# Two reorderings of TensorE's instructions in a twelve-stage kernel: local attention's scores ahead of the turning, first attention's chunks behind it

### What is the reference?

```python
# first attention: 4 sequences of 512 tokens, 16 heads of width 64
raw_attn = jnp.einsum('bshe,bthe->bsth', Q, K * inv_sqrt_d)
attn = jax.nn.softmax(raw_attn, axis=2)
A = jnp.einsum('bsth,bthe->bshe', attn, V).reshape(n, s, NUM_HEADS * VALUE_WIDTH)
A = jax.nn.gelu(A, approximate=False)
P = A @ Wpost
return X + P

# local attention: 8 heads of width 64, blocks of 64 queries that see their own and the previous block
sim = jnp.einsum('bhwid,bhwjd->bhwij', bq, bk)
mask = (i < j) | (i > j + WINDOW) | (j == -1)
sim = jnp.where(mask, -jnp.finfo(sim.dtype).max, sim)
attn = jax.nn.softmax(sim, axis=-1)
out = jnp.einsum('bhwij,bhwjd->bhwid', attn, bv)
```

### What was edited?

In the first attention the chunk of a step is issued right behind the turning, and the values product, which was one quarter in each step, is issued as two quarters in each odd step, behind the chunk. In local attention the scores of block u + 3 are issued ahead of the turning of block u, not behind it. The instructions themselves and the lists of the other engines are the same.

```diff
@@ -671,11 +671,12 @@
         if s + 2 < STEPS0:
             scores(s + 2)
         turn(s)
-        if u:
-            values(u - 1, j)
         c = s % (BATCH * KTILES)
         if pair + 1 < PAIRS0 and c < CHUNKS0:
             make(pair + 1, c)
+        if u and j % 2:
+            values(u - 1, j - 1)
+            values(u - 1, j)
     for j in range(KTILES):
         values(STEPS0 // KTILES - 1, j)
     for g in range(GROUPS):
@@ -2199,9 +2200,9 @@
         for u in range(DEEP):
             scores(u)
         for u in range(RUNS):
-            turn_probs(u)
             if u + DEEP < RUNS:
                 scores(u + DEEP)
+            turn_probs(u)
             if u:
                 values(u - 1)
             if u % 2 and u > 1:
```

### Where does the old version spend its time?

How to read it: one execution, slowest core, us unless ns; L and a number is a source line. 1 busy time by engine, 2 the same in 40 slices (tenths; PEclk the granted TensorE clock), 3 DMA queues, 4 the chain that set the end, 5 groups by cost and what they waited for, 6 DMA issues and landing times.

```text
span 3959.5 us, 53435 instructions
## 1 busy us (share of the span) xinstructions
PE 3036.1 (77%) x17760; PEld 1907.7 (48%) x17760; DVE 2231.6 (56%) x6100; ACT 1538.6 (39%) x3901; POOL 267.3 (7%) x416
## 2 busy tenths in 40 slices
PE   4699999557777769997778776463639289899699
PEld 4444445535645644444565564461439234444344
DVE  1376765257658655766766764237424455566545
ACT  2466666235535523554544552111102012355222
POOL 2100000110000000000000000321030300111000
PEclk7899999789989988998999997787759589899699
DMA  4200000430100100001010011451027135000044
GB/s 147 90 1 1 1 1 1 130 93 6 31 26 4 33 16 0 1 1 35 12 25 26 12 25 57 151 151 54 25 77 216 28 82 122 11 1 1 4 103 111
DMA packets 98560, 189.39 MB, mean 48 GB/s; under 512 B 14976, under 2 KB 61184, under 8 KB 93696
## 3 DMA queue, kind: packets, MB, share of 16 engines
q1 hardware_dynamic: 89824, 168.76, 15.4%
q0 software_dynamic: 7424, 16.86, 1.4%
q10 hardware_dynamic: 1056, 0.52, 0.0%
HBM read 148.53 MB, written 20.53 MB: 43 GB/s over the span
## 4 chain that ended last, share of the span: by engine, by line
PE 60%; DVE 21%; issue 4%; POOL 4%; DMA 4%; ACT 3%; DVEq 2%; SPq 0%; POOLq 0%; ACTq 0%
PE ps L1588 6%; PE ps L936 5%; PE ps L1331 4%; PE ps L633 3%; PE ps L645 3%; PE ps L950 3%; PE ps L2162 3%; PE ps L658 3%; PE ps L964 3%; PE ps L1599 3%; DVE arena L2435 2%; POOL slots_in L333 2%; POOL arena L339 2%; PE ps L2230 2%; DVE arena L2445 2%
## 5 line engine op out<-in xcount | busy, mean ns | idle before, releaser
L950 PE MATMUL ps<-arena 32*128 32x512 f32 (+3 forms) x1024 | 330.3, 586 | 9.9 <-ACT arena L1068 9.7
L936 PE MATMUL ps<-arena 32*128 32x512 f32 (+3 forms) x1024 | 328.4, 595 | 10.0 <-DVE arena L1119 4.8
L1068 ACT ACTIVATE arena<-ps 128x512 f32<-128x512 f32 (+3 forms) x384 | 199.2, 549 | 275.8 <-DVE ps L1155 139.1
L1588 PE MATMUL ps<-xT,arena 128*128 128x512 f32 x544 | 257.9, 598 | 1.4 <-ACT arena L233 1.4
L2435 DVE CUSTOM_DVE_ANT_0 arena<-ps,arena 128x128 f32<-128x128 f32 x512 | 118.1, 287 | 198.7 <-PE ps L2162 198.4
L763 DVE TENSOR_REDUCE arena<-ps 128x2 f32<-128x1024 f32 x128 | 156.8, 1225 | 124.8 <-PE ps L633 124.5
L2137 PE MATMUL ps<-ident,arena 128*128 128x128 f32 x1024 | 144.3, 299 | 87.5 <-DVE arena L2419 82.4
L2303 ACT ACTIVATE arena<-arena 128x128 f32<-128x128 f32 x512 | 197.5, 388 | 5.0 <-DVE arena L2435 5.0
L936 PEld LDWEIGHTS ps<-arena 32*128 32x128 f32 x1024 | 146.6, 198 | 106.6 <-DVE arena L1122 61.3
L2137 PEld LDWEIGHTS ps<-ident,arena 128*128 128x128 f32 x1024 | 131.6, 208 | 134.0 <-DVE arena L2419 133.8
L2127 PE MATMUL ps<-arena,xT 128*128 128x512 f32 x384 | 179.1, 607 | 10.4 <-DMA arena<-in_lf_scales 7.7
(11 more groups left out here) (303 smaller groups left out, 6540.9 us busy)
## 6 DMA issues: line engine op xcount, KB each, us to landing
arena<-in_l_w SPq DMA_DIRECT2D x80, 512.0 KB, 4.2
arena<-gates_dram SPq DMA_DIRECT2D x64, 512.0 KB, 6.6
arena<-in_l_w SPq DMA_DIRECT2D x48, 514.0 KB, 4.6
arena<-arena SPq DMA_DIRECT2D x128, 128.0 KB, 2.3
arena<-slots_in SPq DMA_DIRECT2D x32, 256.0 KB, 3.0
arena<-in_l_w SPq DMA_DIRECT2D x34, 192.0 KB, 2.4
slots_out<-arena SPq DMA_DIRECT2D x20, 260.0 KB, 5.6
slots_in<-arena POOLq DMA_DIRECT2D x16, 256.0 KB, 10.9
```

The lines of the kernel that those rows point to most:

```text
L936: pe.matmul(k.ps[:, MAX_BANKS[mm % len(MAX_BANKS)], 0:cols], b["q"][group(j), g, bt * SEQ + t * P:bt * SEQ + (t + 1) * P], b["k"][group(j) ...
L950: o = pe.matmul(k.ps[:, bank, first:SEQ], b["k"][group(j), g, bt * SEQ + t * P:bt * SEQ + (t + 1) * P], b["q2"][group(j), it % 2, first:SE ...
L1068: a.activation(to[:, first:SEQ], k.ps[:, bank, first:SEQ], ACT.Exp).then_inc(k.sem("fa_exp"), 1)
L1588: o = pe.matmul(k.ps[:, 4 + 2 * (step % 2) + half, :], weights(step)[:, half * P:(half + 1) * P], k.xT[:, g * GROUP:(g + 1) * GROUP], star ...
```

### How long did it take before?

| | kernel before |
|---|---|
| median of three runs | 3970.22 us (3959.37 to 3976.15) |
| profiled execution, its own time | 3961.28 us |
| span of its profile | 3959.5 us |
| busy: PE, PEld, DVE, ACT, POOL | 3036.1, 1907.7, 2231.6, 1538.6, 267.3 us |
| chain that ended last | PE 60%, DVE 21%, issue 4%, POOL 4%, DMA 4%, ACT 3% |
| mean granted TensorE clock | 0.879 of full speed |
| scores of local attention (L2162), idle of VectorE before L2435 | 198.4 us, 120 times |
| first attention, steps | 164 to 654 us of the span |
| local attention, first scores of the first layer to the last scores of the fourth | 962.3 to 2356.4 us, in four stretches of about 121 us |

### What was expected?

The prediction took TensorE to bound local attention after the change, at 3.0 us a unit against VectorE's 2.64. Its terms, 3970 - 115 - 5, gave 3850 us; it forecast 3848 us, range 3820 to 3888.

### Did it help?

New time over old: 0.9617, so faster.

The changed kernel takes 3815.72 us (median of four runs, 3807.22 to 3822.66) against 3967.38 us for the kernel before (now with a fourth run): a ratio of 0.9617, 95% interval 0.9592 to 0.9642, or 152 us less. The profiled execution took 3810.09 us, with a span of 3808.3 us.

The account below looks back on a forecast made before the run.

Parts of the forecast that it names:

- The mechanism: Local attention: normalize, turn, score and maxima form one chain; scores issued first cut it, and TensorE then bounds the stage.
- The step that failed first: Local attention's four layers: TensorE's 1.07 us wait a unit goes, 124 us at most, taken as 115 us gained.
- The sum: Whole kernel: 3970 us, less 115 for local attention, less 5 for the first attention, gives 3850 us.
- the reduction by 9 us: Local attention: 115 us taken, not 124, since turning still waits for normalizing where no output projection lies between.
- The step that failed second: First attention: TensorE is busy without a break while chunks are made, so order moves little; together about 5 us gained.
- 10 us gained: First attention, steps with chunks: chunks follow turnings of the same full-array shape and values come in one group; estimated 10 us.
- 11 us lost: First attention, steps without chunks: an even step without values may expose half a microsecond for 22 pairs, 11 us.
- the other outcome that the prediction named: Whole kernel: paired values uncover VectorE's chain in the first attention, local attention gains nothing; 4030 us, slower given 0.03.
- Local attention's loop: Local attention, in the 4030 us case: VectorE's loop closes again through the copies, so the local layers gain nothing.

### Why was the prediction right in its direction and too small in its size?

The forecast was 3848 us, with a range of 3820 to 3888; the kernel takes 3815.72.

**The mechanism held.** The prediction said that in local attention normalizing, turning, scores and maxima formed one chain only because TensorE's list had the scores behind the turning, and that with the scores first TensorE would set the unit. The main cause of the gain is this cut chain. With local attention's reordering alone the kernel became 145 us faster of the whole change's 152. Doubling local attention's values products, about 110 us of TensorE work, cost 12 us in the kernel before, where it fell into TensorE's wait, and 105 us in the changed kernel, where there is no such wait. The unit (one block of 64 queries) went from 4.07 to 2.95 us.

**The step that failed first: local attention's gain was sized from a steady stretch and then reduced.** The sum took 1.07 us of wait a unit from the middle of a layer, times 29 units, 31 us a layer; 124 us in all, called the most that it could be; then it subtracted 9 us since "turning still waits a little". The trace of the kernel before, asked for what TensorE's weight loads waited for in the whole of the first layer, has more (L2171 is the turning, L2445 the normalizing):

```profile
PEld ps L2171 <- DVE arena L2445: 34.1, 29, 2.3
```

The weight loads wait 34.1 us in this layer, 134.5 us in the four, and the longest single wait is 2.3 us, twice the mean. These long waits stand in the first units, until VectorE's normalizing is done; the timeline of TensorE's matmuls in the kernel before, at the start of that layer, shows them in brackets:

```profile
967.19 0.66 PE L2171 MATMUL ps<-ident,arena 128*128 128x128 f32 x4 [2.07 <-DVE arena L2445]
967.78 1.09 PE L2162 MATMUL ps<-arena 64*64 64x128 f32 x16
970.87 0.66 PE L2171 MATMUL ps<-ident,arena 128*128 128x128 f32 x4 [2.00 <-DVE arena L2445]
```

In the changed kernel the fourth scores go out with the first three, and the head becomes:

```profile
949.33 3.71 PE L2163 MATMUL ps<-arena 64*64 64x128 f32 x64 [1.18 <-ACT arena L2291]
954.23 0.66 PE L2172 MATMUL ps<-ident,arena 128*128 128x128 f32 x4 [1.20 <-DVE arena L2446]
954.82 1.09 PE L2163 MATMUL ps<-arena 64*64 64x128 f32 x16
955.93 0.66 PE L2172 MATMUL ps<-ident,arena 128*128 128x128 f32 x4
```

From first scores to first values the four layers took 44.3 us before and 29.9 after: 14.4 us of the span that the sum didn't have. Part of this is the clock, as told at the end. From first to last values, the part that the steady stretch stands for, the four layers fell by 127.5 us, so the 124 us were close and the reduction by 9 us was wrong: over the whole first layer after the change, four weight loads of a turning wait for the normalizing, 2.1 us together, and 1.7 us of this stands at the layer's first two turnings; the other 25 that show a wait have at most 0.2 us of issue each. With the heads, local attention gave 141.9 us where the sum had 115: this term was 27 us short.

How far the heads alone count for the kernel is less sure than the rows suggest: with the old order put back in only the first unit of each layer, the heads became 8.9 us longer in the trace, and the kernel, at 3813.02 us, was not measurably slower, in runs that could have hidden 9 us.

**The step that failed second: the first attention was sized as nearly still, because TensorE showed no idle time there.** It was put at a gain of 5 us; its turnings reach over 463.7 us, not 477.2, so 13.5 us. The two figures behind the 5 us, 10 us gained and 11 us lost, add up to a loss of 1 us, not to that gain; no row stood behind the 10. (The 3848 us that were forecast are also 2 us below the sum, 3850.) A TensorE that is busy for 396 of 396 us, as it was in the middle of this stage before the change, can still lose time between groups of different shape. With only the chunk moved behind the turning, 80 steps became 0.18 to 0.20 us shorter each, such as 4.14 to 3.96 us in the timeline, which makes about 15 us, and the stage became 15.5 us shorter. The Trainium skill's page "Perfetto Trace Analysis", section "Identifying the Most-Contended Engine", says that the busy share of matmuls is not a good measure of how close TensorE is to its limit; this stage agrees, fully busy in the profile and yet 15.5 us too long. The Trainium skill's page "TensorEngine Tiling (Array Packing)", section "Key Properties", says that a change of the tiling mode drains TensorE; the trace fits this, with 0.18 us a step where turning (full array) and chunk (full array) came to stand side by side, and the chunk's weights began to load 0.11 us ahead of its matmuls instead of together with them.

Local attention shows the same. In the kernel before, the values product stood behind the scores, whose matmuls each use a quarter of the array (64*64); in the changed kernel it stands behind the turning, of its own shape. Its row before, and then after:

```profile
1021.53 1.16 PE L2185 MATMUL ps<-arena 128*128 128x128 f32 x8
```

```profile
1006.56 1.06 PE L2186 MATMUL ps<-arena 128*128 128x128 f32 x8
```

It takes 1.06 us and not 1.16, which fits a unit of 2.95 us where 3.0 us of TensorE's work had been reckoned.

The loss in the first attention's term was about right in size: in the pairs of steps without chunks, half a microsecond was to be lost where the values no longer cover VectorE's chain. Two rows of the changed kernel show it, the scores and then the turning in the odd step of such a pair; the turning waits for VectorE's normalizing (L774):

```profile
408.88 1.13 PE L633 MATMUL ps<-arena 64*128 64x512 f32 x4
410.49 1.09 PE L645 MATMUL ps<-ident,arena 128*128 128x128 f32 x8 [0.48 <-DVE arena L774]
```

A pair takes 406.80 - 400.22 = 6.58 us in the changed kernel and 6.18 us before (two steps of 3.09), 0.40 us lost, 22 times: an estimated 9 us, where 11 were set down. A pair that makes chunks takes 7.75 us in the changed kernel and 8.29 before, 0.54 us less, 40 times: an estimated 22 us gained, where 10 were set down. Of the 0.54 us, the chunks behind the turnings account for 0.38; putting the values in pairs adds the other 0.16, about 6 us over 40 pairs, and costs the 9 us in the pairs without chunks. So on the whole the pairing is a small loss: without it, with the chunk moved alone, the stage was 2.0 us shorter than in the changed kernel.

Neither miss came from the other outcome that the prediction named, 4030 us. Values in pairs were to uncover VectorE's chain in every even step, by 1.0 us, 62 times: only the pairs without chunks lost time, 0.40 us each. Local attention's loop was to close again through the copies: in the changed kernel TensorE was busy for 45.00 of 45 us in the middle of a layer, and VectorE for 38.60.

The two terms were 27 and 8.5 us too small, both in the same direction, and the rest of the span was 3.7 us longer. The kernel lies only 4 us outside the range, less than its four runs spread (15 us); the near miss speaks for the width of the range and not for the sizes.

### What carries over to other kernels?

Where an engine works through its list in order and waits at one instruction, look for what stands behind it and is ready. Moving that ahead can be worth the whole wait if another engine waits for it in turn, until the fuller engine has no idle time left; here that was 4.07 to 2.95 us a unit. Size such a gain from the waits summed over the whole stage, head included (134.5 us here, of 141.9 measured), and not from the steady stretch times a count. To tell a wait from a limit, double some work on the engine: it cost 12 us where TensorE waited and 105 us where it was the limit. On TensorE, try groups of the same array shape next to each other (0.18 to 0.20 us a step here); a profile that shows it fully busy doesn't exclude that gain.

### What did the runs show of the hardware?

At the head of a layer a lower clock went with some of the waits. The granted clock, the third number from the end, in the first 12 us of the third layer before the change, and then in its first 7.5 us after:

```profile
1934.00:1946.00 12.00, 7.95 (x89) 6.48 (x89) 5.21 (x36) 8.27 (x35) 0.00 (x0) 0.75 0.00 1
```

```profile
1848.00:1855.50 7.50, 6.04 (x88) 5.15 (x88) 5.79 (x43) 6.72 (x29) 0.00 (x0) 1.00 0.01 2
```

Before, TensorE waited 2.06 and 2.00 us at the first two turnings of that layer, and the mean granted clock of the stretch was 0.75, so a part of it ran at 1.2 and not 2.4 GHz; the second scores group behind these waits took 1.97 us, not 1.09. The head lasted 12.0 us there, and 10.2 us in the first layer, where the clock stayed at 1.00 with the same waits. In the profiled execution after the change all four heads ran at 1.00 and lasted 7.4 to 7.5 us. Before the change the heads of the third and the fourth layer had the lower clock, so by the 10.2 us of the other two it cost an estimated 2 x 1.8 us of the 14.4.

What brings the lower clock isn't shown. The same two waits went with 1.00 in the first two layers. With local attention's reordering alone, the fourth head had 0.79 and lasted 8.4 us, with a wait of only 1.02 us at its first turning. With the old order put back in the first unit of each layer, two heads had 0.83 and lasted 10.4 and 10.2 us, and the other two had 1.00 and lasted 9.1 us.
